# One-core decoder layer with a top-2 expert stage: the GpSimd order of round 0's scatters, the form of the tile tables, and the engine that makes the last two groups' rows

### What does this kernel compute?

```python
x = x + gelu(s / norm(s) * sqrt(1024)) @ v        # s = layernorm(x) @ k.T, a bank of 1024 keys
x = x + cross_attention(layernorm(x), ctx)        # 32 contexts of 77 rows
h = rms_weight * rmsnorm(layernorm(x))            # expert layer: 8 experts, inner size 448
top_w, top_i = top_k(softmax(h @ gate_w.T), 2)    # two experts a token, weights made to sum to 1
y = sum over the two experts e of top_w * (silu(h @ w1[e].T) * (h @ w3[e].T)) @ w2[e].T
x = x + hidden + y                                # hidden = layernorm(x), as the layer's input
```

### What does the change do?

1. GpSimd sends the 24 transfers of round 0 in other lots. Before: 6 at the end of iteration 5; 6 after each of the three powers of iteration 6. After: 5 at the end of iteration 5; 1, 4 and 5 after the three powers of iteration 6; 1, 3 and 5 in iteration 7. The 5 transfers of round 1 that stood in iteration 7 go out later, between the first tiles.
2. The tile tables are worked out with a tile's number as the partition: `stage_table` has operands of 128 x 16 or 128 x 1 where `stage_owner` and `stage_rows` had up to 128 x 608. A register is then loaded from partition `n` instead of column `n`.
3. For groups 6 and 7, VectorE makes only the terms (`terms3`); ScalarE makes the rows (`rows3`, four activations a group), between the first tiles. `residual` of groups 5, 6 and 7 moves to other places in ScalarE's list, and `norm3` of group 6 stands before `sums` of group 7 on VectorE.
4. ScalarE instead of GpSimd writes the zeros of the padding rows.

```diff
-        SLOTS = max(COUNTS)
-        tile_no = sb("tile_no", [P, SLOTS])
-        tile_no_i = sb("tile_no_i", [P, SLOTS], I32)
+        slot = sb("slot", [P, 1])
+        slot_i = sb("slot_i", [P, 1], I32)
...
-        past = sb("past", [P, SLOTS, 2 * E])
-        owner, wrap, moved = sb("owner", [P, SLOTS]), sb("wrap", [P, SLOTS]), sb("moved", [P, SLOTS])
-        expert, tile_at = sb("expert", [P, TILES], I32), sb("tile_at", [P, TILES], I32)
+        past, steps_past = sb("past", [P, 2 * E]), sb("steps_past", [P, 2 * E])
+        owner, wrap, moved = sb("owner", [P, 1]), sb("wrap", [P, 1]), sb("moved", [P, 1])
+        expert, tile_at = sb("expert", [P, len(COUNTS)], I32), sb("tile_at", [P, len(COUNTS)], I32)
...
+        ACT_ROWS = prev
+
+        def listed(table, n):
+
+            q = sum(n >= start for start in STARTS) - 1
+            return table[n - STARTS[q]:n - STARTS[q] + 1, q:q + 1]
...
-                sp.reg_load(reg, tile_at[0:1, n:n + 1])
+                sp.reg_load(reg, listed(tile_at, n))
...
-                sp.wait_ge(s["nulls_made"], 2)
+                sp.wait_ge(s["nulls_made"], 1)
...
+            def rows3(g):
+
+                act.wait_ge(s["z_terms"], g + 1)
+                act.wait_ge(sent[g - HB], SENT)
+                for j in range(GT):
+                    h = nc.scalar.activation(kept[:, g % HB, j, :, 0:D], spread(xa[:, g * GT + j, :], 1, 2), ACT.Identity,
+                                             scale=both3[:, j:j + 1], bias=h_shift[:, j:j + 1])
+                h.then_inc(s["h0_ready"], 1)
+
             def residual(g):
 
                 act.wait_ge(s["z_terms"], g + 1)
                 act.wait_ge(s["h0_ready"], g + 1)
-                for t in range(g * GT, (g + 1) * GT):
-                    j = t - g * GT
-                    z = nc.scalar.activation(xa[:, t, :], xa[:, t, :], ACT.Identity, scale=z_scale[:, j:j + 1], bias=z_shift[:, j:j + 1])
+                for j in range(GT):
+                    row = xa[:, g * GT + j, :]
+                    z = nc.scalar.activation(row, row, ACT.Identity, scale=z_scale[:, g % 2, j:j + 1], bias=z_shift[:, g % 2, j:j + 1])
                 z.then_inc(s["z_done"], 1)
+
+            def zero_pads(_):
+
+                act.wait_ge(s["lg_done"], NG)
+                act.wait_ge(s["bn3"], NG)
+                nc.scalar.activation(stream[:, 0:E * R], ones[:, 0:1].broadcast_to([P, E * R]), ACT.Copy,
+                                     scale=0.0).then_inc(s["nulls_zeroed"], 1)
...
-            for step, g in ((keep_x2, prev), (exps, last), (values, last), (residual, prev - 1)):
+            for step, g in ((keep_x2, prev), (exps, last), (values, last)):
                 step(g)
 
             places = {0: [(copy_pT, last)],
-                      3: [(residual, prev)],
+                      1: [(residual, prev - 1)],
+                      3: [(rows3, prev)],
                       5: [(keep_x2, last)],
-                      12: [(shares, 2)],
-                      14: [(residual, last)]}
+                      7: [(residual, prev)],
+                      10: [(rows3, last)],
+                      13: [(shares, 2)],
+                      15: [(residual, last)],
+                      18: [(zero_pads, 0)]}
...
+            def terms3(g):
+                dve.wait_ge(s["r3_ready"], g + 1)
+                wait(dve, s["z_done"], g - 1)
+                wait(dve, s["h0_ready"], g)
+                V.tensor_scalar(z_scale[:, g % 2, :], rstd3, 1.0, None, ALU.add)
+                V.tensor_copy(both[:, g * GT:(g + 1) * GT], both3)
+                V.scalar_tensor_tensor(out=h_shift[:], in0=mv3[:, :, 0], scalar=-1.0, in1=both3, op0=ALU.mult, op1=ALU.mult)
+                V.scalar_tensor_tensor(out=z_shift[:, g % 2, :], in0=mv3[:, :, 0], scalar=-1.0, in1=rstd3,
+                                       op0=ALU.mult, op1=ALU.mult).then_inc(s["z_terms"], 1)
+
             def rows3(g):
-                dve.wait_ge(s["r3_ready"], g + 1)
-                wait(dve, s["z_done"], g)
-                V.tensor_scalar(z_scale[:], rstd3, 1.0, None, ALU.add)
-                V.tensor_copy(both[:, g * GT:(g + 1) * GT], both3)
-                V.scalar_tensor_tensor(out=z_shift[:], in0=mv3[:, :, 0], scalar=-1.0, in1=rstd3,
-                                       op0=ALU.mult, op1=ALU.mult).then_inc(s["z_terms"], 1)
+                terms3(g)
...
-            def stage_owner(q):
-
-                K, marks = COUNTS[q], 2 * E if q == 2 else E - 1
-                link(V.tensor_tensor(past[:, 0:K, 0:marks], spread(starts[:, 1:marks + 1], 1, K), spread(tile_no[:, 0:K], 2, marks), ALU.is_le))
-                link(V.tensor_reduce(owner[:, 0:K], past[:, 0:K, 0:marks], AX.X, ALU.add))
-                at = slice(STARTS[q], STARTS[q] + K)
+            def stage_table(q):
+
+                marks = 2 * E if q == 2 else E - 1
+                link(V.tensor_scalar(past[:, 0:marks], starts[:, 1:marks + 1], slot[:], None, ALU.is_le))
+                V.tensor_reduce(owner[:], past[:, 0:marks], AX.X, ALU.add)
+                link(V.tensor_tensor(steps_past[:, 0:marks], past[:, 0:marks], step_to[:, 0:marks], ALU.mult))
+                link(V.tensor_reduce(moved[:], steps_past[:, 0:marks], AX.X, ALU.add))
                 if q == 2:
-                    link(V.tensor_scalar(wrap[:, 0:K], owner[:, 0:K], float(E), float(-E), ALU.is_ge, ALU.mult))
-                    link(V.tensor_tensor(owner[:, 0:K], owner[:, 0:K], wrap[:, 0:K], ALU.add))
-                    link(V.tensor_scalar(expert[:, at], owner[:, 0:K], float(E - 1), None, ALU.min))
-                else:
-                    link(V.tensor_copy(expert[:, at], owner[:, 0:K]))
-
-            def stage_rows(q):
-
-                K, marks = COUNTS[q], 2 * E if q == 2 else E - 1
-                link(V.tensor_tensor(past[:, 0:K, 0:marks], past[:, 0:K, 0:marks], spread(step_to[:, 0:marks], 1, K), ALU.mult))
-                link(V.tensor_reduce(moved[:, 0:K], past[:, 0:K, 0:marks], AX.X, ALU.add))
-                link(V.scalar_tensor_tensor(out=moved[:, 0:K], in0=moved[:, 0:K], scalar=base[:, 0:1], in1=tile_no[:, 0:K], op0=ALU.add, op1=ALU.add))
-                link(V.tensor_copy(tile_at[:, STARTS[q]:STARTS[q] + K], moved[:, 0:K]))
+                    link(V.tensor_scalar(wrap[:], owner[:], float(E), float(-E), ALU.is_ge, ALU.mult))
+                    link(V.tensor_tensor(owner[:], owner[:], wrap[:], ALU.add))
+                V.tensor_scalar(expert[:, q:q + 1], owner[:], float(E - 1), None, ALU.min)
+                link(V.tensor_scalar(tile_at[:, q:q + 1], moved[:], base[:, 0:1], slot[:], ALU.add, ALU.add))
                 dve.sem_inc(s["stage_ready"], 1)
...
                         stage_parts(0)
-                        stage_owner(0)
                     if step is copy_logits and i == 6:
-                        stage_rows(0)
+                        stage_table(0)
                         stage_taken(0)
                     if step is copy_logits and i == 7:
                         stage_parts(1)
-                        stage_owner(1)
...
-            for step, g in ((sums, last), (norm3, prev), (rows3, prev)):
+            for step, g in ((norm3, prev), (sums, last), (terms3, prev)):
                 step(g)
 
-            places = {1: [(stage_rows, 1)],
+            places = {1: [(stage_table, 1)],
                       2: [(copy_logits, prev)],
                       3: [(add_attn, last)],
                       5: [(norm3, last)],
                       6: [(copy_logits, last)],
                       7: [(choose_first, 2)],
-                      8: [(choose_second, 2)],
-                      9: [(rows3, last)],
+                      8: [(terms3, last)],
+                      9: [(choose_second, 2)],
                       10: [(gaps, 2)],
                       11: [(copy_counts, 2), (next_rows, 2)],
                       13: [(rows_of, 2)],
                       14: [(mix_weights, 2)],
-                      17: [(stage_taken, 1)],
-                      19: [(stage_parts, 2)],
-                      23: [(stage_owner, 2)],
-                      27: [(stage_rows, 2)]}
+                      16: [(stage_taken, 1)],
+                      17: [(stage_parts, 2)],
+                      19: [(stage_table, 2)]}
...
+                pool.wait_ge(s["h0_ready"], ROUNDS[r][-1] + 1)
...
-            SENDS = {5: (0, 0, 0, 6), 6: (6, 6, 6, 0), 7: (0, 0, 0, 5)}
+            SENDS = {5: (0, 0, 0, 5), 6: (1, 4, 5, 0), 7: (1, 3, 5, 0)}
 
             def iteration(i):
                 if i == FIRST:
@@ -1277,19 +1299,18 @@
                 if i < HB:
                     targets(i)
                 leave = SENDS.get(i, (0, 0, 0, 0))
-                leaving = rows[0 if i < 7 else 1]
                 for n, (step, d) in enumerate(((scale1, 1), (scale2, -1), (scale3, -2))):
                     if on(i + d):
                         step(i + d)
-                    send(leaving, leave[n])
```

(29 more changed lines are left out.)

### What does the profiler show before the change?

How to read it: one execution, slowest core, us unless ns; L and a number is a source line. 1 busy time by engine, 2 the same in 40 slices (tenths; PEclk the granted TensorE clock), 3 DMA queues, 4 the chain that set the end, 5 groups by cost and what they waited for, 6 DMA issues and landing times.

```text
span 420.8 us, 8034 instructions
## 1 busy us (share of the span) xinstructions
PE 366.0 (87%) x2193; PEld 298.3 (71%) x2193; DVE 270.7 (64%) x811; ACT 222.9 (53%) x492; POOL 207.0 (49%) x214
## 2 busy tenths in 40 slices
PE   4499999999998993988677698999999999999960
PEld 3276657677766771757566688999999999999950
DVE  0233234744569643686589988888888888888842
ACT  1343686868684765366444434555555555555510
POOL 1131454542433778345732656777433333339880
PEclk9889999999999998899699989999999999999985
DMA  8902323320200111003101213243211111236724
GB/s 246 267 11 67 97 75 107 105 78 29 82 26 5 50 59 45 27 13 95 53 19 34 64 50 111 78 116 89 72 52 53 52 52 50 61 94 188 245 76 156
DMA packets 31720, 34.18 MB, mean 81 GB/s; under 512 B 5072, under 2 KB 24656, under 8 KB 31680
## 3 DMA queue, kind: packets, MB, share of 16 engines
q1 hardware_dynamic: 27360, 24.76, 20.8%
q0 software_dynamic: 4320, 8.92, 6.2%
HBM read 21.66 MB, written 12.01 MB: 80 GB/s over the span
## 4 chain that ended last, share of the span: by engine, by line
PE 55%; DVE 14%; POOL 13%; issue 8%; ACT 4%; DMA 4%; SPq 0%; POOLq 0%; DVEq 0%; ACTq 0%
PE s L400 22%; PE o_acc L417 8%; PE gb L611 6%; POOL hrows L1263 4%; PE gb L613 3%; POOL yrows L1329 3%; PE vb L608 2%; PE tb L608 2%; POOL xa L1320 2%; DMA hk<-yrows 2%; PE ab L608 2%; POOL xa L1323 2%; PE vb L481 1%; PE o_acc L585 1%; ACT raw L701 1%
## 5 line engine op out<-in xcount | busy, mean ns | idle before, releaser
L1329 POOL DMA_INDIRECT yrows<-ysb,xT_s x71 | 68.4, 963 | 76.8 <-DVE ysb L1140 70.1
L611 PE MATMUL gb<-w,turned_hi 112*128 x284 | 90.5, 367 | 1.4 <-DVE ysb L1140 1.4
L1263 POOL DMA_INDIRECT hrows<-hk,pos x64 | 62.8, 981 | 20.1 <-issue 18.6
L400 PE MATMUL s<-w_hi,hT_hi 128*128 x142 | 62.9, 443 | 4.4 <-DVE hT_lo L1128 4.4
L417 PE MATMUL o_acc<-shared,vN_s 128*128 128x512 f32 x128 | 66.3, 609 | 0.2 <-ACT shared L668 0.2
L668 ACT ACTIVATE shared<-s 128x512 f32<-128x512 f32 x64 | 37.5, 596 | 51.7 <-PE s L400 51.6
L613 PE MATMUL gb<-w,turned_lo 112*128 x284 | 64.1, 226 | 0.0
L611 PEld LDWEIGHTS gb<-w,turned_hi 112*128 112x128 f32 x284 | 56.3, 198 | 6.2 <-issue 1.9
L613 PEld LDWEIGHTS gb<-w,turned_lo 112*128 112x128 f32 x284 | 55.1, 194 | 0.0
L1123 DVE SCALAR_TENSOR_TENSOR shared<-silu,xT_s,s 128x448 f32<-128x448 f32 x71 | 48.2, 679 | 7.8 <-PE s L400 2.7
L400 PE MATMUL s<-w_hi,hT_lo 128*128 x142 | 52.9, 372 | 0.0
(11 more groups left out here) (195 smaller groups left out, 799.9 us busy)
## 6 DMA issues: line engine op xcount, KB each, us to landing
xT_s<-hrows SPq DMA_DIRECT2D x71, 65.0 KB, 1.8
hk<-yrows SPq DMA_DIRECT2D x8, 512.0 KB, 4.4
w_raw<-w13T SPq DMA_DIRECT2D x8, 448.0 KB, 3.7
xT_s<-xT SPq DMA_DIRECT2D x8, 256.0 KB, 4.5
out<-xa SPq DMA_DIRECT2D x8, 256.0 KB, 2.5
w_raw<-w2T SPq DMA_DIRECT2D x8, 224.0 KB, 4.3
cT<-ctxT SPq DMA_DIRECT2D x8, 154.0 KB, 3.2
yrows<-ysb,xT_s POOLq DMA_INDIRECT x71, 2.3
```

The source lines that it names most:

```text
L400: mm = nc.tensor.matmul(dst, left[a], right[b], start=(k == 0), stop=(k == 2))
L611: nc.tensor.matmul(gbank[:, 0:2 * P], aT_hi[:, u, c, :], w2_2[:, bass.ds(at_c, 2 * P)], start=(c == 0), stop=False)
L1263: G.indirect_dma_start(hrows, bass.IndirectOffsetOnAxis(pos[k][:, t:t + 1], 0), kept[:, t // GT % HB, t % GT, k, :], None).then_inc(sent[t ...
L1329: G.indirect_dma_start(yrows, bass.IndirectOffsetOnAxis(hrow[:, m % RING, D:D + 1].bitcast(U32), 0), ysb[:, m % FU, :], None).then_inc(y_f ...
```

### What were the times without the change?

| | before |
|---|---|
| device time, median of 3 (lowest to highest) | 422.95 us (422.34 to 424.02) |
| the profiled execution's own time | 422.56 us |
| its span | 420.8 us |
| TensorE matmul busy (share of the span) | 366.0 us (87%) |
| VectorE / ScalarE / GpSimd busy | 270.7 us (64%) / 222.9 us (53%) / 207.0 us (49%) |
| busy from 160 to 170 us: TensorE / VectorE / GpSimd | 2.54 / 4.39 / 7.95 us, granted clock 0.74 |
| busy from 200 to 220 us (20 us) | 14.31 / 13.84 / 12.03 us, granted clock 0.83 |
| busy from 220 to 260 us (40 us) | 32.02 / 35.95 / 20.74 us, granted clock 0.96 |
| busy from 260 to 380 us (120 us), TensorE | 120.00 us, granted clock 1.00 |

### What did the forecast say?

TensorE was taken to wait for other engines, with VectorE the bound in the first tiles, until TensorE is full from 260 us. Sum: 6.5 + 1 - 1.5 + 3.5 = 9.5 us, so 413.5 us, range 409.5 to 418.5.

### Faster or slower?

The edit saved 2.9% of the run time.

| | before | after |
|---|---|---|
| device time, median of 4 (lowest to highest) | 422.78 us (422.34 to 424.02) | 410.30 us (409.36 to 412.04) |
| ratio, with its 95% interval | | 0.9705 (0.9665 to 0.9745) |
| the profiled execution's own time / span | 422.56 / 420.8 us | 409.36 / 407.6 us |
| TensorE matmul busy | 366.0 us | 365.1 us |

What follows compares the result with a forecast made beforehand.

Steps and rivals of the forecast that it cites:

- The stall: TensorE's 7.5 us wait for one group's probabilities, behind six scatters ahead of GpSimd's power: about 6.5 us of it go.
- The clock after the stall: TensorE's clock, 0.74 in the stretch of the large wait, should not fall: about 1 us more gained.
- The give-back: Round 0's last five scatters go behind a power; first tile arrives near 188 us, wanted near 186.5 us: 1.5 us lost.
- The first tiles: VectorE bounds the first tiles and loses 5 us of work; less ScalarE's added passes and crowded tiles, 3.5 us gained.
- The tables in that term: In the first tiles, VectorE saves about 0.5 us on each of four table passes of 787 ns.

### Why was the prediction right in its main cause and its range, and where its sum was short?

The prediction was 413.5 us (409.5 to 418.5); the kernel takes 410.30 us, from 422.78 us. It is faster, first, because fewer GpSimd scatters stand ahead of the power of group 4 (the inverse square roots, also made by GpSimd): 10 instead of 18 since the power of group 3. VectorE waits for this power and makes group 4's rows and then group 5's probabilities, for which TensorE waits. With GpSimd's new order alone the kernel took 416.4 us beside 422.3 us, and with only that order undone the changed kernel took 417.0 us. That is about half of the gain, 5.9 to 6.7 us. The other half came in the first expert tiles: 3.3 us where ScalarE took rows over from VectorE, 1.0 us by the narrow tables, and a rest that was not tried by itself.

- **The stall (predicted 6.5 of 7.5 us).** Right in size. TensorE's wait for the probabilities of group 5 fell from 7.46 to 0.85 us. Before, the power of group 4 began at 162.62 us at the end of six scatters; after, it waited 2.30 us for its operand, so the scatters no longer hold it. The prediction named those six as the cause, though its sum also counted the shorter lot ahead of the power before them (one scatter instead of six). That lot is the larger part: from the power of group 3 to this one GpSimd had no idle time but 0.2 to 0.8 us of issue ahead of each scatter, so all 18 scatters between them count. With nine scatters instead of four right ahead of the power, all else as changed, 15 stood there; the wait was 4.11 us and the kernel took 417.1 us. At 1.27 us for each scatter above 10, less the 2.30 us, 15 and 18 scatters are estimated to delay the power by 4.05 and 7.86 us; it was 3.99 and 7.73 us. Six instead of four right ahead of it, alone, would by the same estimate cost 0.24 us. The Trainium skill ("PSUM — Partial Sum Buffer", section "Engine vs sequencer instructions") calls GpSimd's queue strict FIFO; the trace agrees, with no idle time between the sixth scatter and the power of group 4 in the kernel before.
- **The clock after the stall (predicted 1 us).** Right. The granted clock from 160 to 170 us was 0.74 before and 1.00 after; from the transposes that wait for group 5's probabilities to those for group 6's, the kernel before took 21.28 us and the changed one 20.08 us.
- **The give-back (predicted 1.5 us, because the last five scatters of round 0 go out later and the first tile's load stands behind them).** Right in size. Counted from GpSimd's power of group 3, the changed kernel was 7.9 us ahead of the kernel before at group 6's transposes and 6.4 us ahead at the first tile's transposition (57.99 us before, 51.62 us after). The changed kernel shows only 0.2 us of waiting for the load, but its clock, 0.60 from 180 to 184 us, had made TensorE late by itself. With the rows put back on VectorE the clock was 1.00 there; TensorE then waited 1.3 us for the load, and came at 51.54 us. In both, the first load began 2.08 us after the end of the last of these scatters: they hold the first tile.
- **The first tiles (predicted 3.5 us).** This step failed: the term was mis-sized. Beyond GpSimd's order, the rest of the change was worth 5.3 us (422.3 us to the 417.0 us with the order undone) to 6.1 us (416.4 us with the order alone to 410.3 us). The prediction counted 5 us of VectorE's time (eight row passes, 2.9 us busy, and about 2 us of the tables) and took 1.5 us off for ScalarE's added work. With the rows back on VectorE and off ScalarE the kernel took 413.6 us, 3.3 us more, for eight passes that keep VectorE busy for 2.8 us there; at tile 17 it was 2.8 us late. So this part counted in full, with nothing to be taken off. ScalarE's passes of 592 ns are not free: the first four made VectorE wait 1.27 us for ScalarE's part of a split (below, ScalarE's timeline and then VectorE's), but TensorE's own waits for ScalarE from 150 to 260 us are 0.3 us, and the 3.3 us are what is left after that cost.

```profile
196.47 2.08 ACT L726 ACTIVATE hk<-xa,h_shift,scales 128x256 f32<-128x256 f32 x4
198.46 0.35 ACT L803 ACTIVATE hT_hi<-o_acc,rms_s 128x128 fp32r<-128x128 f32 x1
```

```profile
198.84 0.35 DVE L1150 SCALAR_TENSOR_TENSOR hT_lo<-o_acc,rms_s,hT_hi 128x128 fp32r<-128x128 f32 x1 [1.27 <-ACT hT_hi L803]
```

- **The tables in that term (predicted about 2 us).** Also mis-sized, the other way. The four wide passes went from 0.79 us to about 0.2 us as assumed, but with the wide tables back at their old places the kernel took 411.3 us, only 1.0 us more. The old places spread the last table over three tiles; the new ones put all of it into two, and TensorE has a wait of 2.3 us there. At the new places the narrow form matters: with wide tables there the kernel took 416.6 us. The Trainium skill ("VectorE: DVE Perf Modes", section "The TRN2 errata") gives (N + 151) / 0.96 ns for a float32 `tensor_tensor` add of N elements, which makes an estimated 791 ns for 608 and 174 ns for 16; the trace agrees for the compares and products here, with 784 ns and 0.17 us.
- **What was put at nothing, and what stays open.** The order 5.9 to 6.7 us, the rows 3.3 us and the tables 1.0 us make 10.2 to 11.0 us of 12.5 us. The remainder of about 2 us was not tried by itself. The traces point to a move that the prediction gave no term: VectorE makes the terms of group 6 (`norm3`) ahead of the sums of group 7. Before, VectorE sat idle for 1.54 us ahead of these sums, waiting for ScalarE, and made the terms only behind them; GpSimd's power of group 6 then waited 1.69 us for its operand, and not at all after the change. TensorE's wait for VectorE's part of the second tile's split, which stood behind this power and the rows, fell from 3.83 to 0.78 us. Counted from the power of group 3, the power of group 6 came 1.4 us earlier with this move wherever the scatter order was the same (64.42 us before and 62.98 us with the order undone; 58.15 us with the order alone and 56.78 us with the rows back on VectorE). These kernels differ in the tables, the places of `residual` and the zeros written by ScalarE too, so this is not shown alone. The differences of about 1 us are of the size of the spread between executions, and the changed kernel was timed in another session than the kernels with parts undone.

### What carries over to other kernels?

On an engine that works in program order, ask of each short operation that another engine waits for what bulk work stands ahead of it, back to the last time that the engine was idle, and not only in the lot right ahead. Scatters that fit into the slack before its operand comes do not delay it, and each scatter beyond that delays the power by about 1.27 us (0.96 us and 0.30 us of issue) here. Where one engine sets the pace, read all the waits of the bottleneck engine for it: here those for the sums (8.4 us before) and those for the splits (4.4 us) both fell. And spread extra work over several tiles: 3 us more of VectorE in one tile cost 3.8 us there, while the whole change back to wide tables, with the last one in three pieces, cost about 1 us in all.

### What did the runs show of the hardware that was not expected?

A wait of the same length at the same place was not always followed by the same clock. In the changed kernel, TensorE's wait of 2.22 us before group 6's transposes was followed by a granted clock of 0.60 from 180 to 184 us, and from 188 to 196 us the clock was 1.00. With the rows of groups 6 and 7 put back on VectorE, the same wait of 2.22 us left 1.00 from 180 to 184 us, and the clock fell to 0.73 from 188 to 192 us, after the wait of 1.3 us for the first load. The windows of the changed kernel, and then of the one with rows on VectorE:

```profile
180.00:184.00 4.00, 3.04 (x11) 2.45 (x12) 1.26 (x4) 1.13 (x3) 1.61 (x2) 0.60 0.13 43
```

```profile
180.00:184.00 4.00, 1.89 (x11) 1.49 (x12) 1.75 (x7) 2.04 (x8) 2.26 (x3) 1.00 0.16 50
...
188.00:192.00 4.00, 4.00 (x23) 3.72 (x22) 2.99 (x17) 2.06 (x9) 1.72 (x3) 0.73 0.50 120
```

Where the clock fell decided here whether it cost: ahead of the first load it was hidden behind the scatters, behind the load it delayed the tiles. Counted from the power of group 3, the first tile's transposition came at 51.62 and 51.54 us in these two kernels, and its first product at 53.01 and 54.12 us. A comparison of two such kernels by single profiles carries about 1 us of this, an estimate from this pair.
